# The dense stages of the last two layers of a graph network, done pair by pair inside the last three gather passes

### What is the reference?

```python
# end of layer 3: second relational convolution (3 edge types), relu, linear
h = jax.nn.relu(_rgcn(h, src, tgt, edge_type, c2_wrel, c2_wroot, c2_b))
x = x + (h @ lin_w + lin_b)
# layer 4: two convolutions with 16 edge types and 4 blocks of 32 features
h = jnp.maximum(_layernorm(x, axis=-1), 0.0)
def _rgcn_conv(x, src, dst, et, W, root, bias):
    allR = jnp.einsum('nbi,rbio->rnbo', x.reshape(n, B, d), W).reshape(R, n, D)
    msg = allR[et, src]
    ...
    agg = jax.ops.segment_sum(msg * norm[:, None], dst, num_segments=n)
    return agg + x @ root + bias
h = jax.nn.relu(_rgcn_conv(h, src, dst, edge_type, W1, root1, bias1))
x = x + _rgcn_conv(h, src, dst, edge_type, W2, root2, bias2)
```

### What was edited?

The linear layer, the norm, both 16-type tables, the root products and the output no longer are stages of their own. `beside` walks a pass in turns of eight groups; after each group's gather work an engine does one step `s` of the dense work of the pair that lies three turns (LEAD) back. The last two pairs are done after the last group, two steps apart. The 16-type table becomes two, since the second is written while the first is read. The staging buffers lie in the part of `big` that no longer is needed, each single instead of double, and a pair's sums are zeroed as soon as they are used. The diff, without most of the removed lines (the old stages are shown above):

```diff
-        table16 = nc.dram_tensor("table16", [NP * T16, D], F32, kind="Internal").ap()
+        table16 = [nc.dram_tensor(f"table16_{k}", [NP * T16, D], F32, kind="Internal").ap() for k in range(2)]
...
-        gather_pass(table3, node, w3)
...
+        rows16 = big[:, NP:NP + 2 * T16 * D].rearrange("p (k r b o) -> p k r b o", k=2, r=T16, b=4)
+        spare = big[:, NP + 2 * T16 * D:3 * NP]
+        stage = [spare[:, k * PAIR:(k + 1) * PAIR] for k in range(6)]
+        GATHERED = 2
+        def beside(eng, gathers, dense, last):
+            def step(u, s, turn):
+                gathers(u, s)
+                if not isinstance(turn, int) or turn >= LEAD:
+                    dense(turn - LEAD, s, u)
+            walked(eng, GROUPS_T, 0, step, LEAD + 2)
+            j = GROUPS_T // TURNS - LEAD
+            for s in range(1, last + 1 + GATHERED):
+                if s <= last:
+                    dense(j, s, GROUPS_T)
+                if s > GATHERED:
+                    dense(j + 1, s - GATHERED, GROUPS_T)
+        def table16_pe(pe, j, k, conv, hs):
+            pe.wait_ge(z_h.sem, z_h.at(j + 1))
+            if k or not first(j, 1):
+                pe.wait_ge(z_v.sem, z_v.at(j * 2 + k))
+                pe.wait_ge(z_a.sem, z_a.at(j * 2 + k))
+            for b in range(4):
+                q = slice(32 * b, 32 * b + 32)
+                last = nc.tensor.matmul(ps[:, 4 + b, :], lhsT=hs[q, k * P:(k + 1) * P], rhs=rel_w[q, conv, :],
+                                        start=True, stop=True)
+            last.then_inc(z_mm.sem, 1)
+        def table16_out(eng, j, k, copy, parts, done):
+            eng.wait_ge(z_mm.sem, z_mm.at(j * 2 + (k + 1)))
+            if not first(j, 1):
+                eng.wait_ge(z_dma[k].sem, z_dma[k].at(j))
+            for b in parts:
+                last = copy(rows16[:, k, :, b, :], ps[:, 4 + b, :].rearrange("p (r o) -> p r o", o=32))
+            last.then_inc(done.sem, 1)
+        def table16_dve(v, j, k):
+            table16_out(v, j, k, lambda to, at: v.tensor_copy(to, at), (0, 1), z_v)
+        def table16_act(act, j, k):
+            table16_out(act, j, k, lambda to, at: act.activation(to, at, ACT.Copy), (2, 3), z_a)
+        def table16_store(sp, j, table):
+            to = table.rearrange("(b p r) d -> p b (r d)", p=P, r=T16)
+            blocks = places_of(nc, sp, block_at, j * 2, 2)
+            for k in range(2):
+                sp.wait_ge(z_v.sem, z_v.at(j * 2 + (k + 1)))
+                sp.wait_ge(z_a.sem, z_a.at(j * 2 + (k + 1)))
+                sp.dma_start(to[:, ds(blocks[k], 1), :].rearrange("p o f -> p (o f)"),
+                             rows16[:, k].rearrange("p r b o -> p (r b o)")).then_inc(z_dma[k].sem, 16)
+        def table16_stored(sp):
+            for k in range(2):
+                sp.wait_ge(z_dma[k].sem, z_dma[k].at(STEPS))
...
+        def gather_dve(v, u, s, code, weight):
+            one_hot(v, u + 1, s + 1, code, weight, P)
+            blocks = blocks_of(nc, v, block_dst, u * G)
+            for k in range(G):
+                add_sum(v, u, s % TURN, k, blocks, P, sumT)
+        def emptied(v, j):
+            v.tensor_scalar(sumT[:, col(j)], iota[:, 0:PAIR], 0.0, None, ALU.mult)
...
+        st, rl, dev, sq, sd, hs = stage
         with ExitStack() as own:
+            gather_bufs(own)
             with nc.Block() as block:
                 @block.sync
                 def _(sp):
...
+                    stepped(sp, STEPS, 1, lambda j, _: table16_store(sp, j, table16[0]))
+                    table16_stored(sp)
+                @block.gpsimd
+                def _(g):
+                    gather_pool(g, table3)
                 @block.scalar
                 def _(act):
+                    gather_act(act, -2, -2)
+                    def dense(j, s, u):
+                        if s == 1:
+                            act.wait_ge(y_a.sem, y_a.at(j + 1))
+                            if not first(j, 1):
+                                act.wait_ge(y_mm.sem, y_mm.at(j))
+                            act.activation(rl, st, ACT.Relu).then_inc(y_r.sem, 1)
+                        if s == 3:
+                            act.wait_ge(n_dev.sem, n_dev.at(j + 1))
+                            if not first(j, 1):
+                                act.wait_ge(n_var.sem, n_var.at(j))
+                            act.activation(sq, dev, ACT.Square).then_inc(n_sq.sem, 1)
+                        if s == 4:
+                            act.wait_ge(n_var.sem, n_var.at(j + 1))
+                            if not first(j, 1):
+                                act.wait_ge(z_h.sem, z_h.at(j))
+                            act.activation(sd, ps[:, 3, 0:PAIR], ACT.Sqrt, bias=eps[:, 0:1]).then_inc(n_sd.sem, 1)
+                            act.wait_ge(z_h.sem, z_h.at(j + 1))
+                            act.activation(hT[:, col(j)], hs, ACT.Copy).then_inc(z_cp.sem, 1)
+                        if s in (5, 6):
+                            table16_act(act, j, s - 5)
+                    beside(act, lambda u, s: gather_act(act, u, s), dense, 6)
                 @block.tensor
                 def _(pe):
+                    pe.wait_ge(z_w.sem, z_w.at(128))
+                    def dense(j, s, u):
+                        if s == 1:
+                            pe.wait_ge(y_r.sem, y_r.at(j + 1))
+                            if not first(j, 1):
+                                pe.wait_ge(y_x.sem, y_x.at(j))
+                            nc.tensor.matmul(ps[:, 2, 0:PAIR], lhsT=lin[:], rhs=rl, start=True, stop=True)\
+                                .then_inc(y_mm.sem, 1)
+                        if s == 2:
+                            pe.wait_ge(y_x.sem, y_x.at(j + 1))
+                            if not first(j, 1):
+                                pe.wait_ge(n_dev.sem, n_dev.at(j))
+                            nc.tensor.matmul(ps[:, 2, PAIR:2 * PAIR], lhsT=mean_w[:], rhs=xT[:, col(j)],
+                                             start=True, stop=True).then_inc(n_mean.sem, 1)
+                        if s == 3:
+                            pe.wait_ge(n_sq.sem, n_sq.at(j + 1))
+                            if not first(j, 1):
+                                pe.wait_ge(n_sd.sem, n_sd.at(j))
+                            nc.tensor.matmul(ps[:, 3, 0:PAIR], lhsT=mean_w[:], rhs=sq, start=True, stop=True)\
+                                .then_inc(n_var.sem, 1)
+                        if s in (4, 5):
+                            table16_pe(pe, j, s - 4, 0, hs)
+                    beside(pe, lambda u, s: gather_pe(pe, u, s % TURN), dense, 6)
                 @block.vector
                 def _(v):
+                    v.wait_ge(z_w.sem, z_w.at(128))
+                    v.memset(sumT, 0.0)
+                    one_hot(v, 0, 0, node, w3, P)
+                    def dense(j, s, u):
+                        if s == 1:
+                            if not first(j, 1):
+                                v.wait_ge(y_r.sem, y_r.at(j))
+                            v.wait_ge(g_add.sem, g_add.at(u * G))
+                            v.tensor_tensor(st, sumT[:, col(j)], hT[:, col(j)], ALU.add).then_inc(y_a.sem, 1)
+                        if s == 2:
+                            v.wait_ge(y_mm.sem, y_mm.at(j + 1))
+                            v.scalar_tensor_tensor(xT[:, col(j)], ps[:, 2, 0:PAIR], lin_b[:, 0:1], xT[:, col(j)],
+                                                   ALU.add, ALU.add).then_inc(y_x.sem, 1)
+                            emptied(v, j)
+                        if s == 3:
+                            v.wait_ge(n_mean.sem, n_mean.at(j + 1))
+                            if not first(j, 1):
+                                v.wait_ge(n_sq.sem, n_sq.at(j))
+                                v.wait_ge(z_h.sem, z_h.at(j))
+                            v.tensor_tensor(dev, xT[:, col(j)], ps[:, 2, PAIR:2 * PAIR], ALU.subtract)\
+                                .then_inc(n_dev.sem, 1)
+                        if s == 4:
+                            v.wait_ge(n_sd.sem, n_sd.at(j + 1))
+                            v.reciprocal(sd, sd).then_inc(n_rec.sem, 1)
+                            v.wait_ge(n_rec.sem, n_rec.at(j + 1))
+                            if not first(j, 1):
+                                v.wait_ge(z_mm.sem, z_mm.at(j * 2))
+                                v.wait_ge(z_cp.sem, z_cp.at(j))
+                            v.scalar_tensor_tensor(hs, dev, 0.0, sd, ALU.max, ALU.mult).then_inc(z_h.sem, 1)
+                        if s in (5, 6):
+                            table16_dve(v, j, s - 5)
+                    beside(v, lambda u, s: gather_dve(v, u, s, node, w3), dense, 6)
+                    next_rows(v, E16_AT, 15, T16)
+        gather_over()
+        s_chain.done(done_chain[0])
+        for c in (y_a, y_r, y_mm, y_x, n_mean, n_dev, n_sq, n_var, n_sd, n_rec):
+            c.done(STEPS)
+        table16_over()
+        st, hs = stage[0:2]
...
```

(238 more changed lines are left out.)

40 lines of the change are left out of this document (removed).

### Where does the old version spend its time?

The page is one execution under the profiler, slowest core; times in us unless marked ns, Lnnn a source line. Parts: engine busy times, 40 slices in busy tenths (PEclk is TensorE's granted clock), DMA queues, the critical chain, the costliest instruction groups (busy, mean ns, idle before and its releaser), DMA issues. The chain is left out here.

```text
span 13097.7 us, 176633 instructions
## 1 busy us (share of the span) xinstructions
PE 8251.2 (63%) x35232; PEld 5933.1 (45%) x35233; DVE 7276.9 (56%) x25858; ACT 2519.7 (19%) x9344; POOL 8233.6 (63%) x8440
## 2 busy tenths in 40 slices
PE   0210039377777777777775866669866656666666
PEld 0100039266666666666664642227633323332443
DVE  9700576277767767776776237770244444444444
ACT  0100002144434434433442220001000020002000
POOL 1777777777767767776773037770277617773776
PEclk9865555587767777777776899999855555555555
DMA  4010233222322232232222001120111241124112
GB/s 179 12 41 0 75 95 96 71 75 76 72 66 76 76 64 75 77 71 62 63 63 31 12 27 50 50 49 17 32 52 52 44 172 52 52 51 181 53 52 52
DMA packets 510099, 840.77 MB, mean 64 GB/s; under 512 B 201701, under 2 KB 336601, under 8 KB 484154
## 3 DMA queue, kind: packets, MB, share of 16 engines
q0 software_dynamic: 264704, 488.83, 15.4%
q1 hardware_dynamic: 237850, 335.57, 7.7%
q10 hardware_dynamic: 7200, 13.11, 0.3%
HBM read 555.82 MB, written 280.97 MB: 64 GB/s over the span
## 5 line engine op out<-in xcount | busy, mean ns | idle before, releaser
L983 POOL DMA_INDIRECT msg<-table,idx_now x6656 | 6572.9, 988 | 3782.9 <-ACT idx_now L996 1930.0
L1006 PE MATMUL ps<-oh,msg 128*128 128x128 f32 (+1 forms) x13312 | 4342.7, 437 | 2769.4 <-DMA msg<-table,idx_now 2323.7
L1006 PEld LDWEIGHTS ps<-oh,msg 128*128 128x128 f32 x13312 | 2748.8, 263 | 4427.2 <-DMA msg<-table,idx_now 3380.1
L1038 DVE TENSOR_TENSOR big<-ps,big 128x128 f32 (+1 forms) x6656 | 2116.7, 318 | 2824.4 <-PE ps L1006 1698.1
L996 ACT ACTIVATE idx_now<-idx 128x8 int32 (+1 forms) x840 | 174.6, 208 | 5007.0 <-PE ps L1006 4764.8
L1026 DVE TENSOR_SCALAR oh<-iota,node,w 128x128 f32<-128x128 f32 (+1 forms) x3344 | 1042.4, 391 | 49.5 <-issue 44.6
L694 POOL DMA_INDIRECT edge_list<-word_now,addr_now x784 | 810.2, 1033 | 273.7 <-issue 234.5
L917 POOL DMA_INDIRECT attr_rows<-big,addr_now x784 | 795.4, 1015 | 293.8 <-issue 235.4
L1020 DVE TENSOR_TENSOR oh<-iota,node 128x512 f32<-128x512 f32 x836 | 573.3, 686 | 360.0 <-PE ps L1006 262.6
L379 PE MATMUL ps<-rel_th,rel_oh 128*128 128x19 bf16 x832 | 57.8, 184 | 1055.8 <-DVE rel_th L420 1047.7
L1150 ACT ACTIVATE sorted<-ps 128x259 f32<-128x259 f32 x832 | 322.3, 387 | 1949.9 <-PE ps L1196 1656.3
(11 more groups left out here) (294 smaller groups left out, 14109.1 us busy)
## 6 DMA issues: line engine op xcount, KB each, us to landing
msg<-table,idx_now POOLq DMA_INDIRECT x6656, 2.5
table<-z_rows SPq DMA_DIRECT2D x100, 1024.0 KB, 3.8
attr_rows<-big SPq DMA_DIRECT2D x52, 1032.0 KB, 26.7
ar<-attr_rows SPq DMA_DIRECT2D x832, 64.5 KB
big<-in_edge_attr SPq DMA_DIRECT2D x48, 1024.0 KB
table<-table_rows SPq DMA_DIRECT2D x150, 256.0 KB
table<-big ACTq DMA_DIRECT2D x50, 256.0 KB, 3.1
edge_list<-word_now,addr_now POOLq DMA_INDIRECT x784
```

The source lines that it names most:

```text
L983: g.indirect_dma_start(bufs["msg"][:, s, :], None, table, bass.IndirectOffsetOnAxis(ap=bufs["idx_now"][:, h, s % HALF:s % HALF + 1], axis=0))\
L1006: last = nc.tensor.matmul(sum_of(q, k, width), lhsT=bufs["msg"][:, q * G + k, :], rhs=bufs["oh"][:, (q % 2) * G + k, :], start=True, stop= ...
L1038: v.tensor_tensor(at, sum_of(q, k, width), at, ALU.add).then_inc(g_add.sem, 1)
```

### What were the times without the change?

| | |
|---|---|
| median of three runs | 13,101.9 us |
| profiled execution | 13,099.45 us, span 13,097.7 us |
| GpSimd busy | 8,233.6 us (63%) |
| TensorE matmul busy | 8,251.2 us (63%) |
| VectorE busy | 7,276.9 us (56%) |
| ScalarE busy | 2,519.7 us (19%) |
| stores of the 16-type tables | 100 of 1,024 KB |

### What did the forecast say?

It took GpSimd's issue of indirect transfers to bound the gather passes. Of 591 us idle, flushes of 55, 45 and 30 us stay, saving 461 us; less 80 us lost in passes, about 380 us: 12,720 us, range 12,640 to 12,820.

### What happened to the run time?

Faster: a run takes 3.4% less time than it did.

The changed kernel takes 12,655.2 us, the median of four runs (12,652.7 to 12,661.7), against 13,103.1 us: a ratio of 0.966 with a 95% interval of 0.964 to 0.967, 448 us less. The profiled execution has a span of 12,651.4 us; before it was 13,097.7 us.

A forecast was written before the change was run, and what follows sets the result against it.

The forecast's parts named there:

- the idle stretches lie on the path: Between the gather passes and at the end: GpSimd's idle 322, 203 and 65.7 us, 591 us together, all lie on the path.
- a flush: Behind each of the three passes: the last two pairs must wait for complete sums, leaving 55, 45 and 30 us.
- the 461 us predicted: Between the passes and at the end: saving predicted from the 591 us of GpSimd idle time after the flush stays.
- the 591 us counted as idle: Between the passes and at the end: GpSimd's idle stretches of 322, 203 and 65.7 us together.
- TensorE, in order, falls behind in the first pass: First pass: TensorE waits for VectorE and ScalarE in five of eight groups, holding up the buffers, 40 us in all.
- 1 to 2 us per turn: First pass: perhaps this much lost per turn when TensorE falls behind GpSimd's 5 us per group; 40 us in all.
- GpSimd's own issue becomes slower: In the three passes: dense work slows GpSimd's issue, costing 25, 10 and 5 us; a recurrent pass lost 50.
- the passes might stretch by over 6 us per turn: All 75 turns: in-order waits and gathers queueing behind stores give 13,110 us or more; slower was given 0.02.
- 80 expected: In the three passes: total predicted loss in us, from GpSimd's slower issue (25, 10, 5) and TensorE's waits (40).

### Why was the prediction right, and which term was too large?

The main cause of the 448 us: linear layer, norm, both tables, root products and output ran in stretches in which GpSimd, which sets the pace of the gather passes, issued nothing. Inside the passes that work costs little, because GpSimd needs 5 us for a group of four gathers and the other engines have time left. Idle time fell from 586.2 us (317.7, 202.3 and 66.2) to 111.5 us (45.6, 42.1 and 23.8): 474.7 us saved. The passes together gave back 28.1 us. With the first pass alone put back as it was, 234 of the 448 us went away again, where the sum over its spans said 237.

- *That the idle stretches lie on the path, and that a flush (the work of the last pairs, whose sums are complete only at the end of a pass) of 55, 45 and 30 us stays:* right. 45.6, 42.1 and 23.8 us were left. The estimate came from a pass of the first layer, which does its recurrent cell inside the pass in the same way and left 49 us. The saving came out 14 us larger than the 461 us predicted, although some 5 of the 591 us counted as idle were GpSimd's own long first issue.
- *That TensorE, in order, falls behind in the first pass and holds up the buffers by 40 us:* right in the main, and the size was partly luck. Pauses of GpSimd beyond its usual 0.30 us add up to 39 us, 1.6 us per turn (eight groups of gathers). With the two halves of a table one more group apart, all work the same, they fell to 10 us and the pass from 1086 to 1058 us. Twice the stores in that pass raised them only to 49 us, and the second pass, which stores as much, has none. But 12 of the 39 us ran through ScalarE, which also works in order and copied the indices for GpSimd only after its own dense step. And the "1 to 2 us per turn" was not worked out: the prediction took half a table to cost TensorE four products of 1.11 us each, but these overlap and keep it busy for 2.1 us; over half of the longest group (8.3 us) is a wait of 4.4 us for VectorE.
- *That GpSimd's own issue becomes slower, by 25, 10 and 5 us:* wrong, and the term that was mis-sized: the mean issue went from 0.953 to 0.954 us in the first pass, and the other two passes became 7 and 5 us shorter. The prediction took the 50 us that a recurrent pass lost and scaled them by how much dense work a pass holds. With the one-hot matrices of the second and third pass built as the recurrent passes build theirs (one comparison of two inputs in SBUF, in place of four with one such input and two scalars; the edges' weights left out), VectorE was busy 93 and 88 us less and GpSimd's issue still grew, from 0.946 to 0.963 us and from 0.946 to 0.955 us, the passes by 15 and 8 us. An issue that begins while such a comparison runs, with more than some 0.15 us of it left, waits for its end: the 52 late issues of the second pass each ended 0.81 to 0.82 us after it. In a recurrent pass of the kernel before, where the mean issue is 1.009 us, 110 issues wait in this way, for 35.5 us, about two thirds of what that pass loses; the rest falls on its other operations, which were not separated. What the change moved in reads PSUM or has one input in SBUF for the most part: no issue was late behind the copies of a table from PSUM, and the few operations with two inputs in SBUF made issues of the first pass late by 0.5 us in all.
- *That the passes might stretch by over 6 us per turn:* didn't happen; the worst pass lost 1.6 us per turn.

The forecast of 12,720 us was 65 us too high: 14 us from the saving and 52 us from the passes (80 expected, 28 measured), nearly all of it GpSimd's issue: 40 us that didn't come, and some 11 us because the second and third pass no longer began with a long first issue, which the prediction had no term for.

The Trainium skill, "SBUF — State Buffer", section "SBUF: two separate sides", says that VectorE and GpSimd share one pair of ports, that a VectorE operation with two inputs in SBUF takes it for its whole length, though only against a GpSimd operation that reads SBUF, and that the other then waits in full. The run with the one-hot by one operation agrees. Of 56 issues of its second pass that began while such an operation was running and had at least 0.16 us left, 51 were late, by up to 0.52 us, and ended at a fixed 0.81 to 0.82 us after it, as in a full wait. Most issues that overlap one took 0.94 us as usual, because it had all but ended when they began, or began after them. Read with that section, an indirect gather would be an operation that reads SBUF; the run shows the wait, not what is read.

### What carries over to other kernels?

Where one engine's issue sets the pace of a long pass, first add up the time in which that engine does nothing between the passes: that sum, less the flush of the last tiles, is what moving work into the pass can give, and here it was met within 3%. What the first pass paid here followed from consecutive steps in which in-order engines wait for each other for longer than GpSimd's 5 us per group, and not from the total of busy time: the same work with two such steps put apart lost 28 us less. An engine's slowdown in another pass should not be scaled by busy time before it is known which operations cause it; here the starts and ends in the trace told it, operation by operation.

### What did the hardware show that was not expected?

The first issue of a pass can take much longer: 6.64 us, 6.64 us and 6.65 us at the start of the three last passes of the kernel before, where the usual one takes 0.94 us. In the changed kernel the second and third pass, begun after 46 and 42 us without an issue, start at 0.94 us, and these 5.7 us are about what they are shorter by (7 and 5 us). With the first pass put back as it was, the second pass began after 321 us and paid 6.65 us again:

```profile
10752.69 6.65 POOL L983 DMA_INDIRECT msg<-table,idx_now  x1 [321.21 <-ACT idx_now L996]
...
11841.13 0.94 POOL L983 DMA_INDIRECT msg<-table,idx_now  x1 [42.24 <-ACT idx_now L996]
```

In all six traces every pass that began after more than 200 us without an issue has one long issue among its first seven, and no pass that began after less than 60 us has one. It need not be the first: the changed kernel's first pass begins after 543 us with an issue of 0.94 us, and its seventh took 6.28 us. One pass earlier in the kernel, begun after 531 us, paid 20.2 us. Whether the pause itself is the cause, or something that happens during it, was not tried.

TensorE's granted clock was 0.50 in the plain passes, which is the lower of its two levels (1.2 of 2.4 GHz); with the dense work inside it was 0.58 in the first pass and 0.53 in the second, and stayed at 0.50 in the third; a table matmul took 1.12 us in the mean inside the passes and 1.11 us outside.
